# Sigmoid attention's last batch in another order, and an expert's last tile that ends with its rows

**Profile.** The page is one execution under the profiler, slowest core; times in us unless marked ns, Lnnn a source line. Parts: engine busy times, 40 slices in busy tenths (PEclk is TensorE's granted clock), DMA queues, the critical chain, the costliest instruction groups (busy, mean ns, idle before and its releaser), DMA issues. The chain is left out here.

```text
span 1061.7 us, 29057 instructions
## 1 busy us (share of the span) xinstructions
PE 811.9 (76%) x10485; PEld 613.4 (58%) x10486; DVE 551.9 (52%) x2134; ACT 534.9 (50%) x1002; POOL 456.0 (43%) x454
## 2 busy tenths in 40 slices
PE   3888888887211689676753599999999998279996
PEld 3777776665000356454531366677677674179996
DVE  1377666676388554333113246656566652545563
ACT  1444445553100133222212499999999997146663
POOL 2021122221200578888872222764674554524443
PEclk9899999998555599989875699999999999679999
DMA  2151111101120334433332654454354361223331
GB/s 55 44 180 45 45 30 44 42 16 39 46 7 0 85 58 78 75 67 66 42 33 53 167 147 102 92 141 122 88 140 106 83 142 32 66 80 93 90 93 35
DMA packets 73164, 78.79 MB, mean 74 GB/s; under 512 B 19611, under 2 KB 61467, under 8 KB 73059
## 3 DMA queue, kind: packets, MB, share of 16 engines
q1 hardware_dynamic: 52675, 57.50, 20.9%
q0 software_dynamic: 19136, 17.96, 9.3%
q10 hardware_dynamic: 1248, 1.87, 0.7%
HBM read 46.89 MB, written 30.83 MB: 73 GB/s over the span
## 5 line engine op out<-in xcount | busy, mean ns | idle before, releaser
L1469 ACT ACTIVATE d_weights<-d_ps 125x750 f32<-125x750 f32 x384 | 284.8, 794 | 38.3 <-PE d_ps L1312 28.4
L1312 PE MATMUL d_ps<-d_qs,d_ks 96*32 96x375 bf16 (+1 forms) x3072 | 197.9, 329 | 13.2 <-DMA d_qs<-split_q 12.5
L1404 PE MATMUL d_ps<-d_weights,d_v_wide 125*32 125x188 f32 (+2 forms) x2944 | 192.6, 332 | 0.0
L541 POOL TENSOR_TENSOR rs<-ve,minus_half 125x6 f32<-125x6 f32 x24 | 32.5, 1354 | 201.2 <-DVE ve L591 201.2
L1404 PEld LDWEIGHTS d_ps<-d_weights,d_v_wide 125*32 125x32 f32 x2944 | 95.7, 111 | 31.1 <-issue 0.7
L985 POOL DMA_INDIRECT residual_rows<-c_ys,c_ids_out x64 | 101.9, 1592 | 24.8 <-issue 20.4
L1312 PEld LDWEIGHTS d_ps<-d_qs,d_ks 96*32 96x32 bf16 (+1 forms) x3072 | 77.2, 97 | 58.2 <-issue 20.2
L1538 POOL DMA_INDIRECT moe_rows<-d_rows,d_place x48 | 59.1, 1232 | 116.3 <-DVE d_place L1699 87.2
L974 POOL DMA_INDIRECT c_xs<-x_rows,c_ids x64 | 63.8, 997 | 80.5 <-DVE c_ids L1082 65.2
L1060 ACT ACTIVATE c_hT<-c_ps,c_b 128x512 f32<-128x512 f32 x64 | 44.0, 687 | 98.2 <-PE c_ps L1023 97.9
L1898 POOL DMA_INDIRECT out<-e_out,e_token x54 | 52.4, 970 | 76.8 <-DVE e_out L2001 75.9
(11 more groups left out here) (265 smaller groups left out, 1552.5 us busy)
## 6 DMA issues: line engine op xcount, KB each, us to landing
e_rows<-moe_rows SPq DMA_DIRECT2D x54, 128.5 KB, 2.1
split_k<-d_parts SPq DMA_DIRECT2D x8, 562.5 KB
d_ks<-split_k SPq DMA_DIRECT2D x16, 281.2 KB
d_qs<-split_q SPq DMA_DIRECT2D x15, 281.2 KB
c_w<-L_ffn_W SPq DMA_DIRECT2D x16, 256.0 KB, 3.1
split_q<-d_parts SPq DMA_DIRECT2D x7, 562.5 KB, 3.5
xpad<-x SPq DMA_DIRECT2D x16, 187.5 KB, 3.1
x_rows<-x SPq DMA_DIRECT2D x8, 375.0 KB
```

The lines of the kernel that those rows point to most:

```text
L1312: mm = pe.matmul(out[c:end], lhsT[:, c:end], rhs, tile_position=(0, c), **flags)
L1404: mm = pe.matmul(ps_ao[half][32 * j:32 * j + 32, columns], v_wide[:, i, GROUP_HEADS * g + j, :], weights[:, s % WEIGHT_RING, j, columns], ...
L1469: act.activation(weights[:, s % WEIGHT_RING, 2 * u:2 * u + 2, :], ps_scores[u], ACT.Sigmoid, scale=HEAD_D ** -0.5)\
```

**Old kernel.**

| what | us |
|---|---|
| median of three runs (lowest, highest) | 1063.57 (1061.91, 1064.26) |
| profiled execution: its time, its span | 1063.5, 1061.7 |
| sigmoids (ACT, L1469) busy, of 384 instructions | 284.8 |
| scores and values on PE (L1312, L1404) busy | 197.9, 192.6 |
| scatter of rows to the experts' regions (POOL, L1538), 48 | 59.1 |
| experts' products on PE (L1920, L1929) busy | 60.7, 60.5 |

**Reference program.**

```python
# sigmoid attention, 8 batches of 750 tokens, 8 heads of 16
q, k, v = (x @ Wq + bq, x @ Wk + bk, x @ Wv + bv)     # split in heads
attn = sigmoid(einsum('bhqd,bhkd->bhqk', q, k) * SCALE)
h = h + einsum('bhqk,bhkd->bhqd', attn, v) @ Wo + bo   # heads joined
# router and experts
xf = layernorm(h)
logits = xf @ Wr + br
topk_logits, idx = top_k(logits, 1)                    # one expert a token, gate softmax of one = 1
for e in range(8):
    oe = relu(xf @ W1[e] + b1[e]) @ W2[e] + b2[e]
    out = out + where(idx == e, gate * oe, 0)
return h + out
```

**Modification.** In the last batch the pieces C0 and C1 of the batch before come two steps later and the third piece of W0 a step earlier; the last counts of half 0 come after the last values; VectorE chooses for half 0 before it takes the output of half 1, and copies the attention output of half 1 before it places half 0; GpSimd takes the root for half 1 before it scatters half 0, and two of the three last scatters of half 0 after it; the last norm is VectorE's. Blank rows are written once, early, in the convolution's stage, to the first 128 rows of each region. An expert's last tile now begins so that it ends with the expert's last row, if the expert has two tiles or more; rows that it takes for the second time get an out-of-range number added to their token number. The table of tiles is made with a tile on each partition and turned by two products of TensorE.

```diff
+def store_blanks(sp, T, moe_rows):
+
+    for e in range(EXPERTS + 1):
+        sp.dma_start(moe_rows[e * REGION:e * REGION + 128, :], T.blank[:]).then_inc(T.blanks_stored, 16)
...
 step(0, True, True, False)
 load_late_weights(nc, sp, T, a1, f1)
+store_blanks(sp, T, moe_rows)
 step(1, True, True, True)
...
-    LAST_PIECES_AT = {0: (("W0", 2),), 2: (("W1", 0),), 3: (("W1", 1),), 4: (("W1", 2),), 6: (("C0", 0),), 11: (("C1", 0),),
-                      19: (("W0", 0), ("W0", 1)), 20: (("W0", 2),), 23: (("C0", 0),)}
+    LAST_PIECES_AT = {0: (("W0", 2),), 2: (("W1", 0),), 3: (("W1", 1),), 4: (("W1", 2),), 8: (("C0", 0),), 13: (("C1", 0),),
+                      19: (("W0", 0), ("W0", 1), ("W0", 2))}
...
-    def store_blanks(eng, experts):
-
-        for e in experts:
-            at = eng.value_load(T.ends[0:1, e:e + 1], min_val=0, max_val=EXPERTS * REGION)
-            eng.dma_start(moe_rows[bass.ds(at, 128), :], T.blank[:]).then_inc(blanks_stored, 16)
...
-        sp.wait_ge(ends_ready, 1)
-        store_blanks(sp, range(0, EXPERTS, 2))
...
         for u in range(2):
             values(BATCH - 1, STEPS - 1, u)
+        counts(BATCH - 1, 0)
         for i in range(H):
             output_tile(BATCH - 1, 1, i)
         counts(BATCH - 1, 1)
+        pe.wait_ge(of_tile_ready, 1)
+        for n in range(2):
+            mm = pe.matmul(ps[0:1, 0, 64 * n:64 * n + MAX_TILES], of_tile[:, n:n + 1], T.ident[0:MAX_TILES, 0:MAX_TILES],
+                           start=True, stop=True)
+        mm.then_inc(table_turned, 1)
+        pe.wait_ge(back_ready, 1)
+        pe.matmul(ps[:, 3, 0:MAX_TILES], ones_f[:], back_of[:], start=True, stop=True).then_inc(table_turned, 1)
...
-        act.wait_ge(ends_ready, 1)
-        store_blanks(act, range(1, EXPERTS, 2))
...
-            for t in range(H * half, H * half + H):
-                norm = pool.tensor_scalar(rows[:, t, 0:D], rows[:, t, D:2 * D], mv2[:, t, 0:1], rs2[:, t:t + 1],
-                                          ALU.subtract, ALU.mult)
-            norm.then_inc(rows_ready, 1)
+            if (b, half) != (BATCH - 1, 1):
+                for t in range(H * half, H * half + H):
+                    norm = pool.tensor_scalar(rows[:, t, 0:D], rows[:, t, D:2 * D], mv2[:, t, 0:1], rs2[:, t:t + 1],
+                                              ALU.subtract, ALU.mult)
+                norm.then_inc(rows_ready, 1)
...
-            _, has_prepare, has_close = shown(b)
+            has_make, has_prepare, has_close = shown(b)
             if has_close:
                 close_rsqrt(b - 1, 0)
+            if not has_make:
+                close_rsqrt(b - 1, 1)
             if b == 2:
                 pool.wait_ge(h3_loaded[2], 16 * (BATCH - 2))
             add_bias(b, 0)
             if has_close:
                 scatter(b - 1, 0)
+            if has_close and has_make:
                 close_rsqrt(b - 1, 1)
...
+        pool.wait_ge(T.blanks_stored, 16 * (EXPERTS + 1))
         for b in range(BATCH):
             step(b)
         b = BATCH - 1
         close_rsqrt(b, 0)
-        scatter(b, 0, range(H - 1))
+        scatter(b, 0, range(1))
         close_rsqrt(b, 1)
-        scatter(b, 0, range(H - 1, H))
+        scatter(b, 0, range(1, H))
         scatter(b, 1)
...
+        def last_norm(b):
+            for t in range(H, TILES):
+                norm = dve.tensor_scalar(rows[:, t, 0:D], rows[:, t, D:2 * D], mv2[:, t, 0:1], rs2[:, t:t + 1],
+                                         ALU.subtract, ALU.mult)
+            norm.then_inc(rows_ready, 1)
+
+        def tile_table():
+
+
+
+            dve.tensor_tensor(counted[:], filled[0:MAX_TILES, 0, :], region_f[:], ALU.subtract)
+            dve.drain()
+            dve.tensor_scalar(tiles_i[:], counted[:], 127.0, None, ALU.add)
+            dve.drain()
+            dve.tensor_scalar(tiles_i[:], tiles_i[:], 7, None, ALU.logical_shift_right)
+            dve.drain()
+            dve.tensor_copy(tiles[:], tiles_i[:])
+            dve.drain()
+            dve.tensor_tensor_scan(tiles_to[:], tiles[:], T.zeros[0:MAX_TILES, 0:EXPERTS], 0.0, ALU.add, ALU.add)
+            dve.scalar_tensor_tensor(spare[:], tiles[:], 128.0, counted[:], ALU.mult, ALU.subtract)
+            dve.drain()
+            dve.tensor_scalar(passed[:], tiles_to[:], tile_f[:, 0:1], None, ALU.is_le, ALU.add, accum_out=expert_f[:])
+            dve.scalar_tensor_tensor(before[:], tiles_to[:], tile_f[:, 0:1], tiles[:], ALU.is_le, ALU.mult)
+            dve.scalar_tensor_tensor(spare[:], tiles[:], 2.0, spare[:], ALU.is_ge, ALU.mult)
+            dve.drain()
+            dve.scalar_tensor_tensor(back[:], tiles_to[:], next_tile[:, 0:1], spare[:], ALU.is_equal, ALU.mult)
+            dve.scalar_tensor_tensor(row_f[:], expert_f[:], float(REGION), tile_rows[:], ALU.mult, ALU.add)
+            dve.tensor_scalar(of_tile[:, 0:1], expert_f[:], float(EXPERTS - 1), None, ALU.min)
+            dve.drain()
+            dve.scalar_tensor_tensor(before[:], before[:], 128.0, back[:], ALU.mult, ALU.add)
+            dve.drain()
+            dve.tensor_reduce(before_f[:], before[:], AX.X, ALU.add)
+            dve.drain()
+            dve.tensor_tensor(row_f[:], row_f[:], before_f[:], ALU.subtract)
+            dve.drain()
+            dve.tensor_scalar(of_tile[:, 1:2], row_f[:], float(EXPERTS * REGION), None, ALU.min).then_inc(of_tile_ready, 1)
+            dve.wait_ge(table_turned, 1)
+            dve.tensor_copy(T.tile_table[:], ps[0:1, 0, 0:128].rearrange("a (n j) -> a n j", n=2)[:, :, 0:MAX_TILES])\
+                .then_inc(table_ready, 1)
+            dve.tensor_reduce(back_f[:], back[:], AX.X, ALU.add)
+            dve.drain()
+            dve.tensor_scalar(back_of[:], T.ident[0:MAX_TILES, 0:MAX_TILES], back_f[:, 0:1], None, ALU.mult).then_inc(back_ready, 1)
+            dve.wait_ge(table_turned, 2)
+            dve.tensor_scalar(T.again[:], ps[:, 3, 0:MAX_TILES], row_in_tile[:, 0:1], float(NO_TOKEN), ALU.is_gt, ALU.mult)
+            dve.drain()
+
         def last_steps(b):
             take_output(b - 1, 0)
             take_ao(b - 1, 1)
             row_stats(b - 1, 0)
             widen_v(b, 1)
+            choose(b - 1, 0)
             take_output(b - 1, 1)
             row_stats(b - 1, 1)
-            choose(b - 1, 0)
             place_rows(b - 1, 0)
             choose(b - 1, 1)
             place_rows(b - 1, 1)
...
             take_output(b, 0)
             row_stats(b, 0)
             choose(b, 0)
+            take_ao(b, 1)
             place_rows(b, 0)
-            take_ao(b, 1)
             take_output(b, 1)
             row_stats(b, 1)
             choose(b, 1)
+            last_norm(b)
             place_rows(b, 1)
 
...
-        dve.wait_ge(zeroed, 2)
+        dve.wait_ge(zeroed, 3)
         dve.tensor_copy(filled[:, 0, :], region_i[:])
+        dve.tensor_copy(region_f[:], region_i[0:MAX_TILES, :])
+        dve.tensor_copy(row_in_tile[:], T.partition[:])
+        dve.tensor_copy(tile_f[:], T.partition[0:MAX_TILES, :])
+        dve.tensor_scalar(next_tile[:], T.partition[0:MAX_TILES, :], 1.0, None, ALU.add)
+        dve.tensor_scalar(tile_rows[:], T.partition[0:MAX_TILES, :], 128.0, None, ALU.mult)
...
-        dve.drain()
-        dve.tensor_copy(T.ends[:], filled[0:1, 0, :]).then_inc(ends_ready, 1)
-        tile_table(dve, T, table_ready)
+        tile_table()
...
     def rows_placed(sp):
...
-        sp.wait_ge(blanks_stored, 16 * (EXPERTS + 1))
...
-            dve.tensor_copy(token[r][:], rows[r][:, 2 * D:ROW1])
+            dve.tensor_tensor(token[r][:], rows[r][:, 2 * D:ROW1], T.again[:, bass.ds(j, 1)], ALU.add)
```

More of the change, by code:

```diff
@@ L69, in constants @@
     T.blank = ctx.enter_context(nc.sbuf_tensor("blank", [128, ROW1], F32))
-    T.ends = ctx.enter_context(nc.sbuf_tensor("ends", [1, EXPERTS], I32))
     T.zeros = ctx.enter_context(nc.sbuf_tensor("zeros", [128, 128], F32))
     T.center = ctx.enter_context(nc.sbuf_tensor("center", [128, 128], F32))
[L73 to L83, removed]
+    T.tile_table = ctx.enter_context(nc.sbuf_tensor("tile_table", [1, 2, MAX_TILES], I32))
+    T.again = ctx.enter_context(nc.sbuf_tensor("rows_taken_again", [128, MAX_TILES], F32))
+    T.blanks_stored = ctx.enter_context(nc.semaphore("blanks_stored"))
     T.h3_loaded = [ctx.enter_context(nc.semaphore(f"h3_loaded_{n}")) for n in range(3)]
@@ L141, in _ @@
             pool.memset(T.blank[:, 2 * D:ROW1], float(NO_TOKEN)).then_inc(filled, 1)
-            pool.iota(T.region_i[:], pattern=[[REGION, EXPERTS]], base=0, channel_multiplier=0).then_inc(filled, 1)
-            pool.iota(T.tile_i[:], pattern=[[1, MAX_TILES]], base=0, channel_multiplier=0).then_inc(filled, 1)
             pool.iota(T.partition[:], pattern=[[0, 1]], base=0, channel_multiplier=1).then_inc(made, 1)
             pool.wait_ge(made, 4)
-            pool.wait_ge(filled, 5)
+            pool.wait_ge(filled, 3)
         @block.vector
@@ L158, in conv_and_causal_attention @@
```

(37 more changed lines are left out.)

**Predicted.** The prediction took a chain, not one engine, to bound the kernel. Last batch 3.9 plus load 4.6 less constants 0.6 made about 8 us, so 1055.5 us, 8 times in 10 between 1051.5 and 1060.5.

**Effect.** The edit saved 0.84% of the run time.

The changed kernel took 1053.07 us (median of five runs, 1050.92 to 1054.82); the kernel before, with two runs more than ahead of the prediction, 1061.91 us. The ratio is 0.9916, with a 95% interval of 0.9894 to 0.9938: 6.6 to 11.3 us less of 1061.91. The two profiled executions lie further apart, 1061.7 and 1049.2 us of span; 2.3 us of that are already there when the last four sigmoids ahead of attention's last batch start, in stages that the change hardly touches.

The account below looks back on a forecast made before the run.

Parts of the forecast that it names:

- The two waits of ScalarE, 1.39 and 2.79 us in the last batch, go: Attention's last batch: both ScalarE waits go, less 0.2 us that it waits anyway, about 3.9 us gained.
- With the root first and the counts two steps later: Attention's last batch: GpSimd's root before its scatters and TensorE's counts two steps later remove both waits, about 3.9 us.
- The last scatter starts 2.3 us earlier against the last sigmoid: Behind the last sigmoid: TensorE's wait, VectorE's placing and GpSimd's last norm leave the path; last scatter 2.3 us earlier.
- The load 5.5 us behind the last scatter's start: Experts' first load follows the last scatter, not blanks: 4.7 us landing, about 0.8 wait and issue; 4.6 us earlier.
- 0.6 us for constants ahead of attention: VectorE ahead of attention: a few small added constants cost some 0.6 us.
- The early blank rows: Early blank rows lie where the DMA queues are mostly free; the sum gave them no cost.
- The way to the other side: Experts' token copy holds VectorE 0.25 us longer in 54 tiles, TensorE waits: 13.5 us added, 1069 us; slower 0.07.

Follow-up runs that it names:

- the second trace before: The kernel before, unchanged, in a second profiled execution: 1062.41 us.

**Why the prediction was right.**

The main cause of the 8.8 us (1061.91 to 1053.07) is shown: waits in attention's last batch and between its last sigmoid and the experts' first load went. Three stretches of the traces hold them. The first, called the last batch here, runs over the last 52 sigmoids (the last batch's 48 and the four ahead of them) and went from 44.58 to 39.16 us. The way from the last sigmoid to the start of the last scatter went from 17.46 to 14.98, and the way from there to the first load from 7.80 to 4.93: 10.8 us together. Each of three parts undone alone in the changed kernel gave its share back and left the other stretches as they were. The old order of the batch before the last one (its two counts earlier, its choice and its root later) brought 5.38 us back, the old order of the last batch's own outputs, choices and scatters 2.60, and blank rows written late behind each expert's last row 2.77, in sum 10.75. In whole times the three came to 4.7, 2.65 and 1.2 us, in sum 8.5; the last of them is within the spread of the executions.

The medians give 8.8 with an interval from 6.6 to 11.3, which holds 10.8. Of the 2 us between, 0.4 are new constants (below); the rest can't be told, since the stages ahead differ by some 3 us from trace to trace.

Point by point:

- **The two waits of ScalarE, 1.39 and 2.79 us in the last batch, go: 3.9 us forecast, 5.4 measured.** The mechanism was right: TensorE stood at a count whose choice VectorE had not made. With that order undone (its counts, its choice and its root as they were), the waits came back as 1.48 and 2.79 us and the kernel took 1057.77 us in place of 1053.07. The size was off because the prediction counted the two waits and not what stood behind the second: TensorE, idle for 2.66 us in the trace before, was granted 0.59 of its clock from 889 to 893 us, right behind it, and three sigmoids there waited 0.42, 0.46 and 0.28 us. The Trainium skill, page "TensorE: Matmul & The Clock Gate", section "What's actually happening", knows two states of this clock, 1.2 and 2.4 GHz; the traces agree, with 0.50 in each microsecond from 890 to 893 and 1.00 ahead of the wait.
- **"With the root first and the counts two steps later": half of that was not needed.** The root alone put back behind GpSimd's three scatters cost 4.37 us of the last batch (1056.18 us in all). The counts alone put back to their old steps cost nothing (39.10 us against 39.16, 1050.64 us in one execution). So the counts did not stand too early for the new order; the choices had come too late. The second was late because VectorE waited 6.19 us for GpSimd's root, and GpSimd was busy with scatters that nothing in attention was waiting for. The first was late because VectorE took the output of half 1 ahead of it and waited 3.29 us for TensorE to make that.
- **The last scatter starts 2.3 us earlier against the last sigmoid: 2.5 measured**, and 2.60 came back with the last batch's own close in its old order (1055.72 us in all). TensorE ends the last values without waiting for a choice, the copy of the attention output starts 0.97 us behind the last sigmoid in place of 4.07, and VectorE does the last norm in 0.86 us, off GpSimd, where it took 2.50.
- **The load 5.5 us behind the last scatter's start: 4.93 measured.** That the blanks and not the scatter held the load was right: late blank rows added to the changed kernel brought back 7.70 us, where it had been 7.80 (1054.24 us in all). The forecast took 4.7 us for the scatter's landing, the median over a stretch with other traffic, and 0.8 for the wait and issue; the last one landed in 3.88, and the load was issued 1.05 us behind that. The Trainium skill, page "DMA: Bandwidth & Descriptors", section "Anatomy of one DMA — SWDGE (gpsimd) path", gives about 2.0 us and bytes by 436 GB/s for a DMA on GpSimd's path, which makes an estimate of 2.3 us for 125 rows of 1028 bytes; the trace says 3.88, and the measurement decides. So the load came 5.35 us earlier against the last sigmoid, and not 4.6.
- **0.6 us for constants ahead of attention: 0.4 measured.** From GpSimd's first fill for sigmoid attention to its first root there it took 4.48 us in both traces before and 4.91 or 4.92 in the six that have the constants. From ScalarE's copy of the turned output weight, which starts ahead of the constants, to the first sigmoid it took 26.66 and 26.75 us before and 26.76 to 27.34 in the six.
- **The early blank rows cost nothing that shows.** They were issued from 50 to 67 us, one of the nine held SyncE's queue for 13.07 us, and the last batch began at 858.83 to 862.12 us in the six traces that have them, 861.31 and 862.16 in the two that have not.
- **The way to the other side, a slower token copy that holds up TensorE, did not happen.** The copy with the second operand took 160 ns in place of 154, and from the first load to the end the span took 130.3 us against 129.7 (129.5 in the second trace before, 129.4 to 130.5 in the five runs of the changed kernel with one thing altered).

The forecast, 8 us less than 1063.57, came to 1055.5 us; the terms for the last batch and the load were too small, by 1.5 and 0.75 us. That the total (8.8 us) lies so near the forecast, while the stretches that it names gave 10.8, is in part luck.

**What to carry to other kernels.**

When TensorE is idle in front of a product, follow the wait back through the other engines' queues before moving the product: here the product's place was innocent once the choices came early, and one small root behind three scatters cost 4.4 us. Price such a wait with what stands behind it: here TensorE worked at half its clock for about 3 us behind a wait of 2.85 us. Where padding is written only because the data's end is known late, see whether the reader can be moved onto data that is already there; the stores then leave the path, and what the reader waits for next (here a scatter's landing, 3.9 us) bounds the gain.

**What the runs showed of the hardware that had not been expected.**

A TensorE wait of 2.66 us (before) or 2.85 us (with the root put back) was followed by about 3 us at half the clock (0.50 granted, the level of 1.2 GHz), in which eight matmuls took some 0.84 us, while the wait of 1.21 us at the first count (before) was not: the clock stayed at 1.00 and the next eight matmuls took 0.50 us as ever. The half clock made the longer wait dearer by half again: with the root put back, the last batch grew by 4.4 us for 2.85 us of waiting.

The three stretches from the last batch to the first load repeat to about 0.1 us from execution to execution, while the time of the same kernel differs by 4 us (1050.92 to 1054.82): what a change of a few microseconds does is better read between two events close to it than from the total.
